# A two-layer cross-attention and mixture-of-experts kernel: row tiles, causal masks, tail products and biases laid out anew

### Which function is being tuned?

```python
x = LN(x + attn(x, ctx, key mask))                       # layer 0, unmasked keys only
x = LN(x + attn(x, x, causal=True))                      # layer 1, 512 keys
x = LN(x + attn(x, ctx))                                 # layer 2, 154 keys
x = LN(x + moe(x, router_w, router_b, w1, b1, w2, b2))   # exact gelu, top 2 of 8

def attn(q_in, kv, ...):
    Q, K, V = q_in @ wq + bq, kv @ wk + bk, kv @ wv + bv # split in 16 heads
    scores = Q K^T / sqrt(8); mask; softmax              # over all keys
    return (softmax @ V) @ wo + bo
```

### What was edited?

- A core owns whole tiles of 128 consecutive rows: tiles 0 and 3 of the sequence, or tiles 1 and 2. Only the own tile of a unit then needs a causal mask, one triangle of 128 by 128, the same on all cores; a neighbouring tile that lies wholly later, or not, is masked by a column of the keys (`neighbour`).
- The tail keys of two groups of heads are laid in different partitions of one tile, so one product with V serves two groups; the tail scores are written in two halves of the array's columns.
- The biases of queries and keys are broadcast to all partitions by DMA and added by VectorE (`sum`), which also empties the PSUM bank; the products with a row of ones go. Casts and subtractions then read the sum from SBUF.
- The lists of all engines are in a new order; the `spin` products number 56, before 40.

```diff
 PE_TEXT = """
-spin.12@7 proj.k.ctx0@0 proj.q.0@1 spin.1@2 proj.q.1@2 spin.2@3 v.ctx0@3 spin.2@4 turn_k.ctx0.1@4 turn_k.ctx0.0@5
-turn_q.0.0@6 turn_q.0.1@7 spin.2@0 a.0.2@0 a.0.12@1 a.0.0@2 a.0.6@3 turn_q.1.0@4 a.0.4@5 a.0.1@6 a.0.9@7 a.0.5@0 a.0.7@2
...
+spin.12@7 proj.k.ctx0@0 proj.q.0@1 spin.5@2 proj.q.1@2 spin.7@3 v.ctx0@3 turn_q.0.0@4 turn_q.0.1@5 turn_k.ctx0.1@6
+turn_k.ctx0.0@7 turn_q.1.0@0 turn_q.1.1@1 a.0.3@2 a.0.2@4 a.0.14@3 a.0.4@5 a.0.10@6 a.0.0@7 a.0.5@0 a.1.4@2 a.0.15@4 a.0.1@5
...
             NTH[_step] = 1 + sum(_s[0] == _step[0] for _s in NTH)
 
 
-EMPTIED = {"proj": ("high", "rest"), "v": ("keep_v",), "turn_k": ("keep_k_even", "keep_k_odd"), "turn_q": ("keep_q",), "a": ("max",),
...
+                sp.dma_start(biases[:, 2:, :].rearrange("p r d -> p (r d)"), ins["biases"][:, 2 * P:].to_broadcast([P, 2 * (NL - 1) * P]))\
+                  .then_inc(late_bias_in, 16)
...
-                act.dma_start(biases[:, :, :], ins["biases"][:, 0:2 * P].rearrange("o (r d) -> o r d", d=P)).then_inc(bias_in, 16)
+                act.dma_start(biases[:, 0:2, :].rearrange("p r d -> p (r d)"), ins["biases"][:, 0:2 * P].to_broadcast([P, 2 * P]))\
+                   .then_inc(bias_in, 16)
                 act.dma_start(cols[:, :], ins["cols"]).then_inc(vec_in, 16)
-
-                act.wait_ge(late_zero, 1)
-                act.dma_start(late_biases[0:1, :, :], ins["biases"][:, 2 * P:].rearrange("o (r d) -> o r d", d=P)).then_inc(late_bias_in, 16)
...
-                    act.wait_ge(done["proj"], NTH["proj", what, key])
+                    act.wait_ge(done["sum"], NTH["sum", what, key])
                     if key == "self1":
...
-                    src = at_bank("proj", what, key)[:, 0:wide(what, key)].rearrange("p (h e) -> p h e", e=HD)
+                    src = rest_of[what, key][:, 0:wide(what, key)].rearrange("p (h e) -> p h e", e=HD)
                     act.copy(by_token(what, key)[:, :, at:at + HD], src).then_inc(done["high"], 1)
...
                 pool.wait_ge(vec_in, 16)
-                pool.memset(k_tok["self0"][:, :, :, MASK_AT:MASK_AT + 1], 0.0)
-                pool.memset(k_tok["self0"][:, :, :, MAX_AT:SLOT], 1.0).then_inc(k_marks["self0"], 1)
+                pool.memset(k_tok["self0"][:, 0:1, :, MASK_AT:MASK_AT + 1], 0.0)
+                pool.tensor_copy(k_tok["self0"][:, 1, :, MASK_AT], neighbour[:, 0:1].to_broadcast([P, H]))
+                pool.memset(k_tok["self0"][:, :, :, MAX_AT:MAX_AT + 2], 1.0)
+                pool.memset(k_tok["self0"][:, :, :, LATE_AT:SLOT], 0.0).then_inc(k_marks["self0"], 1)
                 pool.memset(k_tok["ctx2"][:, :, :, MAX_AT:SLOT], 1.0)
                 pool.tensor_copy(k_tok["ctx2"][:, :, :, MASK_AT], pad_mask.rearrange("p (t o) -> p t o", o=1).to_broadcast([P, 2, H]))\
                     .then_inc(k_marks["ctx2"], 1)
                 for u in range(2, UNITS):
-                    pool.memset(q_tok[u][:, :, :, MASK_AT:MASK_AT + 1], 1.0)
-                    pool.memset(q_tok[u][:, :, :, MAX_AT:SLOT], 0.0).then_inc(late_q_marks, 1)
+                    late = KEY_TILES[u] == 4
+                    pool.memset(q_tok[u][:, :, :, MASK_AT:MASK_AT + 1], 0.0 if late else 1.0)
+                    last = pool.memset(q_tok[u][:, :, :, MAX_AT:SLOT], 0.0)
+                    if late:
+                        before = mine(last)
+                        pool.wait_ge(pool_step, before)
+                        last = pool.memset(q_tok[u][:, :, :, LATE_AT:LATE_AT + 1], 1.0)
+                    last.then_inc(late_q_marks, 1)
...
                     pool.wait_ge(done["keep_k_even"], NTH["keep_k_even", key, 1])
                     pool.wait_ge(done["keep_k_odd"], NTH["keep_k_odd", key, 1])
-                    pool.wait_ge(pool_step, tail_now if key == "ctx0" else consts)
-                    for a in range(2):
-                        src = k_heads[key][:, :, P:KCTX].rearrange("p (g a j) n -> p g a j n", g=G, a=2)[:, :, a]
-                        to = k_tail[key][:, :, a, 2 * STRIP * a:2 * STRIP * (a + 1)].rearrange("p g (j n) -> p g j n", j=2)
-                        last = pool.tensor_copy(to, src)
-                    last.then_inc(done["tails"], 1)
+                    pool.tensor_copy(k_tail[key][:, :].rearrange("p (h n) -> p h n", n=STRIP), k_heads[key][:, :, P:KCTX])\
+                        .then_inc(done["tails"], 1)
...
-                def rest(what, key):
-
-                    n, at = wide(what, key), 2 * HD if what == "k" else 0
-                    dve.wait_ge(done["high"], NTH["high", what, key])
+                def add_bias(what, key):
+                    l, n = LAYER[key] if what == "q" else KEY_LAYER[key], wide(what, key)
+                    dve.wait_ge(done["proj"], NTH["proj", what, key])
+                    if once(dve, "bias", l == 0):
+                        dve.wait_ge(bias_in if l == 0 else late_bias_in, 16)
                     if key == "self1":
                         dve.wait_ge(done["low"], NTH["low", "k", "self0"])
                     if key == "ctx2":
                         dve.wait_ge(done["low"], NTH["low", "k", "ctx0"])
-                    src = at_bank("proj", what, key)[:, 0:n].rearrange("p (h e) -> p h e", e=HD)
-                    to = rest_of[what, key][:, 0:n].rearrange("p (h e) -> p h e", e=HD)
-                    dve.tensor_tensor(to, src, by_token(what, key)[:, :, at:at + HD], ALU.subtract).then_inc(done["rest"], 1)
+                    at = 2 * l + (what == "k")
+                    dve.tensor_tensor(rest_of[what, key][:, 0:n].rearrange("p (t d) -> p t d", d=P),
+                                      at_bank("proj", what, key)[:, 0:n].rearrange("p (t d) -> p t d", d=P),
+                                      biases[:, at:at + 1, :].to_broadcast([P, n // P, P]), ALU.add).then_inc(done["sum"], 1)
+
+                def rest(what, key):
+
+                    n, at = wide(what, key), 2 * HD if what == "k" else 0
+                    dve.wait_ge(done["high"], NTH["high", what, key])
+                    both = rest_of[what, key][:, 0:n].rearrange("p (h e) -> p h e", e=HD)
+                    dve.tensor_tensor(both, both, by_token(what, key)[:, :, at:at + HD], ALU.subtract).then_inc(done["rest"], 1)
...
-                        pe.matmul(dst[:, t * P:(t + 1) * P], rows_in, weight(l, 1 if what == "k" else 0), start=t == 0, stop=False,
-                                  skip_group_check=True)
-                    at = int(what == "k")
-                    if l == 0:
-                        if once(pe, "bias"):
-                            pe.wait_ge(one_set, 1)
-                            pe.wait_ge(bias_in, 16)
-                        one, bias = one_row[:, :], biases[:, at:at + 1, :].to_broadcast([1, nt, P])
-                    else:
-                        if once(pe, "late bias"):
-                            pe.wait_ge(late_one_set, 2)
-                            pe.wait_ge(late_bias_in, 16)
-                        at += 2 * (l - 1)
-                        one, bias = late_one[:, :], late_biases[:, at:at + 1, :].to_broadcast([P, nt, P])
-                    last = pe.matmul(dst[:, 0:nt * P].rearrange("p (t d) -> p t d", d=P), one, bias, start=False, stop=True,
-                                     skip_group_check=True)
+                        last = pe.matmul(dst[:, t * P:(t + 1) * P], rows_in, weight(l, 1 if what == "k" else 0), start=True, stop=True)
                     last.then_inc(done["proj"], 1)
...
                     if LAYER[u] == 1:
                         if once(pe, "causal"):
                             pe.wait_ge(causal_in, 16)
-                        for end in range(nk, wide_a + 1, nk):
-                            last = pe.matmul(dst[:, end - 2 * P:end], ident16, causal[:, 0:2 * P], start=False, stop=True,
-                                             skip_group_check=True)
+                        own, n = (KEY_TILES[u] - 2) * P, len(heads)
+                        last = pe.matmul(dst[:, 0:wide_a].rearrange("p (h k) -> p h k", k=nk)[:, :, own:own + P], ident16,
+                                         causal[:, 0:P].rearrange("p (o k) -> p o k", o=1).to_broadcast([P, n, P]), start=False, stop=True,
+                                         skip_group_check=True)
                     last.then_inc(done["a"], 1)
...
-                                masked = LAYER[u] == 1 and c >= KEY_TILES[u] - 2
+                                masked = LAYER[u] == 1 and c == KEY_TILES[u] - 2
                                 last = pe.matmul(dst[:, at:at + nq], key_rows(u)[:, h, c * P:(c + 1) * P], q_b[u][:, h // 2, :],
                                                  start=i == 0 and c == 0, stop=not masked, skip_group_check=True)
-                            if LAYER[u] == 1:
-                                end = (i + 1) * n_chunks * nq
-                                last = pe.matmul(dst[:, end - 2 * P:end], ident16, causal[:, 2 * P:], start=False, stop=True,
```

(115 more changed lines are left out.)

112 lines of the change are left out of this document (45 added, 67 removed).

### What does the profiler show before the change?

How to read it: one execution, slowest core, us unless ns; L and a number is a source line. 1 busy time by engine, 2 the same in 40 slices (tenths; PEclk the granted TensorE clock), 3 DMA queues, 4 the chain that set the end, 5 groups by cost and what they waited for, 6 DMA issues and landing times.

```text
span 135.8 us, 3697 instructions; the slowest of 8 cores (132.5 to 135.8 us)
## 1 busy us (share of the span) xinstructions
PE 127.3 (94%) x1390; PEld 97.9 (72%) x1390; DVE 89.3 (66%) x277; ACT 75.5 (56%) x195; POOL 43.3 (32%) x104
## 2 busy tenths in 40 slices
PE   6999998999999999999999999998999999999970
PEld 4757865555746867787567866755998799999960
DVE  6243899999750899978997259437937164571542
ACT  2337308463975652694229591741998846588130
POOL 8692949970022613500003200044142003530001
PEclk9999999999999999999999999999999999999999
DMA  4598899930000000000000000000000000000000
GB/s 124 130 290 140 266 328 317 285 90 0 2 5 0 0 0 0 5 0 5 0 0 5 0 5 2 5 0 0 7 0 0 0 5 0 0 23 1 0 2 19
DMA packets 4805, 6.99 MB, mean 52 GB/s; under 512 B 938, under 2 KB 2483, under 8 KB 4788
## 3 DMA queue, kind: packets, MB, share of 16 engines
q1 hardware_dynamic: 4496, 6.73, 17.7%
q10 hardware_dynamic: 292, 0.03, 0.3%
HBM read 6.63 MB, written 0.13 MB: 50 GB/s over the span
## 4 chain that ended last, share of the span: by engine, by line
PE 63%; issue 13%; DVE 12%; ACT 7%; POOL 2%; POOLq 0%; ACTq 0%; DVEq 0%
PE bank L1098 14%; PE bank L1044 6%; PE bank L1075 6%; PE bank L1154 6%; PE bank L1162 5%; ACT probs L495 4%; PE bank L1178 4%; DVE neg_max L749 4%; PE bank L967 3%; PE bank L953 3%; PE bank L1017 2%; PE bank L1029 2%; PE bank L1079 2%; PE bank L1002 2%; PE bank L1066 1%
## 5 line engine op out<-in xcount | busy, mean ns | idle before, releaser
L749 DVE TENSOR_REDUCE neg_max<-bank 128x2 f32<-128x308 f32 (+2 forms) x72 | 35.2, 542 | 1.6 <-PE bank L1050 1.0
L495 ACT ACTIVATE probs<-bank 128x512 f32<-128x512 f32 x48 | 26.0, 612 | 5.4 <-PE bank L1079 3.1
L648 POOL TENSOR_TENSOR rstd<-var_eps,minus_half 128x1 f32<-128x1 f32 (+1 forms) x6 | 3.6, 603 | 48.9 <-DVE var_eps L813 48.9
L1154 PE MATMUL bank<-x_t,w 128*128 128x128 f32 x128 | 16.1, 278 | 0.0
L1154 PEld LDWEIGHTS bank<-x_t,w 128*128 128x128 f32 x128 | 15.0, 192 | 0.6 <-issue 0.5
L527 ACT ACTIVATE v_self<-bank,cols 128x128 f32<-128x128 f32 x32 | 9.1, 407 | 5.1 <-PE bank L1154 5.1
L1044 PE MATMUL bank<-k_ctx,q_a 128*128 128x308 bf16 x48 | 10.4, 309 | 0.1
L527 ACT ACTIVATE long_q_tok<-bank,cols 128x128 f32<-128x128 f32 x32 | 9.0, 394 | 2.1 <-PE bank L1154 2.1
L1075 PE MATMUL bank<-q_b,k_self 128*128 128x128 bf16 x96 | 9.2, 219 | 0.0
L1178 PE MATMUL bank<-warm 128*128 128x256 bf16 x40 | 8.0, 341 | 1.1 <-DVE warm L686 1.1
L1044 PE MATMUL bank<-k_self,q_a 128*128 128x512 bf16 x24 | 8.6, 380 | 0.2 <-ACT k_self L469 0.2
(11 more groups left out here) (179 smaller groups left out, 260.8 us busy)
## 6 DMA issues: line engine op xcount, KB each, us to landing
w<-in_e_w SPq DMA_DIRECT2D x1, 2048.0 KB, 14.8
rows<-in_rows SPq DMA_DIRECT2D x1, 704.0 KB, 9.4
w<-in_w SPq DMA_DIRECT2D x1, 512.0 KB, 4.6
x<-in_x SPq DMA_DIRECT2D x1, 256.0 KB, 7.3
first<-in_first SPq DMA_DIRECT2D x1, 192.0 KB, 2.5
second<-in_second SPq DMA_DIRECT2D x1, 192.0 KB, 2.6
x_rest<-in_x_rest SPq DMA_DIRECT2D x1, 128.0 KB, 2.4
third<-in_third SPq DMA_DIRECT2D x1, 128.0 KB, 2.3
```

Source lines behind the costliest of these rows:

```text
L495: act.activation(to, at_bank("b", u, n)[:, 0:cols_of], ACT.Exp, scale=SCALE).then_inc(done["exp"], 1)
L749: dve.tensor_reduce(neg_max[u][:, t, heads[0]:heads[-1] + 1], src, AX.X, ALU.max, negate=True)\
L1154: last = pe.matmul(dst[:, c * P:(c + 1) * P], w1[:, e, c * P:(c + 1) * P], x_t[NL][:, P * t:P * (t + 1)], start=True, stop=True)
```

### How long did it take before?

| | before |
|---|---|
| median of 3 runs (lowest to highest), us | 138.08 (137.67 to 144.05) |
| the profiled execution: its own time, us | 137.54 |
| its span (the slowest of 8 cores), us | 135.8 |
| spans of all cores, us | 132.5 to 135.8 |
| TensorE busy, us (share of the span) | 127.3 (94%) |
| VectorE busy | 89.3 (66%) |
| ScalarE busy | 75.5 (56%) |
| GpSimd busy | 43.3 (32%) |
| granted TensorE clock, slowest core | 1.000 |

### What happened to the run time?

Run time went up by 1.4%.

| | before | after |
|---|---|---|
| median time, us | 137.88 | 139.55 |
| lowest to highest, us | 137.66 to 144.05 | 138.89 to 140.01 |
| ratio, 95% interval | 1 | 1.0143 (1.0123 to 1.0162) |
| profiled execution: own time / span, us | 137.54 / 135.8 | 140.01 / 138.1 |
| spans of the eight cores, us | 132.5 to 135.8 | 130.5 to 138.1 |

The kernel became 1.4% slower.

The account below looks back on a forecast made before the run. TensorE was taken as the bound (busy 127.3 of 135.8 us), with VectorE binding beside it in places. Head 2, masks 4, tails 3 and later biases nothing made 9 us, less 1.5 for waits: 138.1 to 130.6 us, range 127.5 to 135.0.

Parts of the forecast that it names:

- Head: First projections: three bias products go, 3.7 us, less a 0.42 us sum and the pace-setting GpSimd copies: 2 us gained.
- Masks: Causal masks on TensorE: of 7.7 us, 1.5 us gained while VectorE is nearly full, 2.5 us behind it: 4 us.
- Tail products: Wide and narrow units: half the products go, some 4 us in all; with tail scores, 3 us gained.
- The 16 added warm-up passes: Extra warm-up passes, said to fill idle time; no gain or cost counted.
- The way to the other side: Ten sums, some 3.5 us, on full VectorE and in the exposed query/key splitting chain; product gains become waits: 139 us.
- The gain itself: Whole kernel: 7.5 us off 138.1 us, giving 130.6 us; faster by over 2% given chance 0.87.
- 1.5 us for new waits: Taken off the 9 us summed gain, for waits that appear behind the shorter TensorE work.

### Why was the prediction wrong?

**The main cause.** The change was forecast at 130.6 us and measured at 139.55, 1.4% above the kernel before. The cause is the load that brings the biases to VectorE: 128 KB broadcast to 128 partitions on ScalarE's DMA queue in the first microseconds, where the kernel before loaded 1 KB. With the 128 rows made from a 1 KB row by one product instead, all else as changed, the kernel took 133.4 us, ratio to before 0.967; with the load left out, and with it the biases of layer 0, 132.3 us. The same load added to the kernel before, with nobody waiting for it, made that 1.2% slower. So the load cost the changed kernel 6.2 us by the medians (139.55 - 133.4) or 4.8% by the ratios (1.0143 - 0.9666), and turned a gain of 3.3% into a loss of 1.4%.

**How 128 KB cost 6 us.** Two steps, both found in the trace. The load delays the inputs of the head: on the slowest core the first queries' input landed 5.7 us after its issue instead of 2.6, the input behind it (`x_rest`), issued only then, took 4.1 us instead of 2.4, and the first transposes began 3.2 us behind a core where the two took 4.7 and 2.0 us. About 2 us of these 3.2 come from the second input, which hardly overlapped the bias load; why it was slow on this one core is open. The late core then meets something that the early ones just miss: GpSimd's 3.5 us fill of the self-attention key tile begins ahead of VectorE's cast of the maxima, and on the two late cores the cast takes 2.44 and 3.20 us instead of 0.2 to 0.5. The new order of GpSimd's list left less room for lateness: in the kernel before, the fill stood behind a copy that waits for ScalarE and began 1.60 us after the cast on every core, also with the load added; in the changed kernel it stands ahead of that copy and began only 0.26 to 0.48 us after the cast on the early cores. No run moved the fill back alone. TensorE has 0.5 us of work in 2 us and then, on the slowest core, runs at the half clock (0.50 granted, 1.2 GHz) for 6 us. With that fill cut in eight the ratio fell from 1.014 to 0.989, 3.5 us, and the median of all executions by 2.0 us; where the bias load was issued later still, the ratio fell from 1.030 to 1.003, 3.7 us, and the median by 3.0 us. The remaining 2.2% between 0.989 and 0.967 is put down to the late start itself and the clock that falls in its gaps; these two were not told apart.

**Point by point.**

- *"Head: three products go, 3.7 us, less a sum of 0.42 us ...: 2 us gained."* The step that gave the head 2 us failed. The products went and the sum took 0.42 us, but the wait for the operands of the sum, and for the inputs that their load delays, was put at nothing. On the slowest core the first transposes began at 14.39 us, 2.2 us later than before (12.18), and not 2 us earlier; with the rows made by a product they began at 10.74, 1.4 us earlier. The change showed the DMA's shape, one row turned into 128, ahead of inputs for which TensorE waits; the prediction priced only engines. The time of the 1 KB load was never a bound for one of 128 KB.
- *The granted clock.* The forecast had no term for it. Behind the 2 us with hardly any product it fell to 0.50 for 6 us on the slowest core.
- *"Masks: of 7.7 us ... 4 us."* Half the columns went, but the masks fell only from 15.5 to 11.4 us: a pass of 128 columns was busy 0.22 us, one of 256 columns 0.23 to 0.28. What went from TensorE was 4.1 us and not 7.7. The sum entered only 4 us because VectorE was close to full, so the nearness of the two is luck.
- *"Tail products ... some 4 us in all."* Right: for wide and narrow units together 8.1 us became 4.1, and the wide ones 4.9 became 2.5.
- *"The 16 added warm-up passes fill idle time."* All warm-up passes were busy 10.4 us instead of 8.0; no run took the added ones out, so what they cost or gave is open. They didn't keep the clock up on the slowest core, where it fell to 0.50.
- *The way to the other side*, ten sums on a full VectorE and an exposed chain, 139 us. Its time was nearly the measured one, its mechanism was not: with all ten sums kept and the load gone, the kernel took 133.4 us. The nearness was luck.
- *The gain itself.* With the biases spread by a product it is 4.4 us (137.76 to 133.4 us, measured together) where 7.5 us were forecast: right in sign, somewhat over half the size. On the slowest cores TensorE then had 6.9 us less to do (120.4 busy instead of 127.3) and was idle 2.8 us more (11.3 instead of 8.5), where the forecast took off 1.5 us for new waits.

### What carries over to other kernels?

Where work moves from a product to an elementwise operation, price its operand: a bias row that TensorE reads from one partition must be brought to all 128, and at the start of a kernel that load competes with the inputs that everything waits for (whether its bytes or its 128 small reads cost was not told apart); making the rows on chip from 1 KB cost one product of at most 1.2 us and one copy of 0.37 us. When the cores of a run fall in two groups, compare a late and an early core of the same trace: the first wait that is longer shows where the lateness starts, and the first instruction that is itself longer shows what it ran into. A long fill on GpSimd beside casts on VectorE should be cut in pieces, or, as in the kernel before, kept behind a wait for a step that comes after the cast (not tried in the changed kernel): fixed orders of each engine don't fix which of the two comes first.

### What was not expected of the hardware?

- A cast of 128 x 16 values on VectorE took 2.44, 3.20 and 3.53 us when it came after the start of a 3.5 us fill of GpSimd, 0.2 to 0.5 us outside it, and 0.3 to 0.6 us inside the fill when the same fill was cut in pieces of about 0.48 us.
- One broadcast load of 128 KB took 3.9 to 6.3 us to land in the changed kernel and its variants, and 7.3 us on the slowest core of the kernel before with it added, while a plain load of 192 KB took 2.6 to 3.8 us in the kernel before and in the two variants without the broadcast.
- Equal programs on eight cores ended 7.6 us apart, where the times to landing of two inputs differed by 1.1 and 2.0 us (the slowest core of the changed kernel against its fastest).
